# A transformer block in float32: projections of k and q moved across the border between two batches

**Trace summary.** One profiled execution on the slowest core, in us unless ns is written; L12 is line 12 of the kernel. 1 busy time (PEld: TensorE's weight loads), 2 busy tenths in 40 slices (PEclk: granted clock), 3 DMA queues, 4 the chain that ended last, 5 costly groups with the idle time before them and its releaser, 6 DMA issues.

```text
span 1007.5 us, 17044 instructions
## 1 busy us (share of the span) xinstructions
PE 976.4 (97%) x5699; PEld 369.7 (37%) x5699; DVE 874.2 (87%) x1237; ACT 698.0 (69%) x1371; POOL 648.4 (64%) x936
## 2 busy tenths in 40 slices
PE   3899999999999999999999999999999999999998
PEld 1232333343433434333343433434333343433334
DVE  7889998989999798998979899898898979889772
ACT  1267776767677676776767677676777767687784
POOL 5758486594846858486584847749485685847344
PEclk8589999999999999999999999999999999999999
DMA  5420111112011120211212011120201112010001
GB/s 168 153 87 23 58 31 58 57 38 71 21 47 57 46 68 19 69 31 58 58 39 71 19 50 56 52 63 29 73 17 58 58 45 66 22 65 21 13 14 34
DMA packets 41178, 52.44 MB, mean 52 GB/s; under 512 B 19073, under 2 KB 25858, under 8 KB 41090
## 3 DMA queue, kind: packets, MB, share of 16 engines
q1 hardware_dynamic: 40466, 50.45, 15.8%
q10 hardware_dynamic: 624, 0.89, 0.3%
HBM read 33.53 MB, written 12.57 MB: 46 GB/s over the span
## 4 chain that ended last, share of the span: by engine, by line
PE 73%; DVE 16%; issue 4%; ACT 3%; POOL 2%; DMA 1%; ACTq 0%; POOLq 0%; DVEq 0%; SPq 0%
PE cps L618 20%; PE scT L606 17%; PE sc L593 16%; DVE negm L884 10%; PE misc L560 6%; PE misc L582 5%; PE misc L568 2%; ACT probs L749 2%; PE misc L573 2%; PE misc L530 2%; DVE gt L920 1%; DVE hst L976 1%; ACT xnT L724 1%; ACT hT L737 1%; PE misc L524 1%
## 5 line engine op out<-in xcount | busy, mean ns | idle before, releaser
L749 ACT ACTIVATE probs<-scT 128x512 f32<-128x512 f32 x996 | 542.3, 596 | 229.8 <-PE scT L606 227.2
L884 DVE TENSOR_REDUCE negm<-sc 128x2 f32<-128x1024 f32 x512 | 607.0, 1214 | 91.7 <-PE sc L593 85.9
L606 PE MATMUL scT<-Q,K 75*128 75x512 bf16 x996 | 382.2, 384 | 0.0
L593 PE MATMUL sc<-K,Q 72*128 72x512 bf16 x1024 | 356.6, 387 | 9.6 <-DVE negm L884 6.5
L618 PE MATMUL cps<-probs,V 128*32 128x512 f32 x2048 | 273.6, 606 | 0.5 <-ACT probs L749 0.5
L606 PEld LDWEIGHTS scT<-Q,K 75*128 75x128 bf16 x996 | 97.4, 98 | 249.7 <-ACT probs L749 192.2
L593 PEld LDWEIGHTS sc<-K,Q 72*128 72x128 bf16 x1024 | 100.2, 99 | 101.8 <-DVE negm L884 38.3
L1141 POOL TENSOR_TENSOR hh<-gt,up 128x352 f32<-128x352 f32 x64 | 58.9, 932 | 61.0 <-DVE gt L920 54.1
L1130 POOL TENSOR_TENSOR hh<-hh,hmag 128x704 f32<-128x704 f32 x32 | 54.0, 1686 | 50.4 <-DVE hmag L839 50.4
L1092 POOL TENSOR_SCALAR mp<-negm 128x16 bf16<-128x16 f32 x64 | 18.7, 293 | 90.3 <-DVE negm L884 90.3
L618 PEld LDWEIGHTS cps<-probs,V 128*32 128x32 f32 x2048 | 40.3, 108 | 91.4 <-ACT probs L749 56.4
(11 more groups left out here) (142 smaller groups left out, 1027.8 us busy)
## 6 DMA issues: line engine op xcount, KB each, us to landing
Q<-q_scr SPq DMA_DIRECT2D x64, 288.0 KB
q_scr<-qp SPq DMA_DIRECT2D x48, 128.0 KB, 1.7
K<-k_scr SPq DMA_DIRECT2D x90, 48.0 KB
x_all<-x SPq DMA_DIRECT2D x16, 256.0 KB, 7.2
rep<-d_scr SPq DMA_DIRECT2D x16, 256.0 KB, 3.4
out<-ob SPq DMA_DIRECT2D x16, 256.0 KB, 2.0
qs<-qc SPq DMA_DIRECT2D x15, 160.0 KB, 2.3
k_scr<-kp SPq DMA_DIRECT2D x48, 32.0 KB
```

Source lines behind the costliest of these rows:

```text
L593: nc.tensor.matmul(sc[:, q % NS, :], Q[0:KC, par, h, t * P:t * P + P], K[0:KC, par, h // GH, :], start=True, stop=True).then_inc(s_sc, 1)
L606: nc.tensor.matmul(transposed(b, e), K[0:KM, par, g, c * P:c * P + P], Q[0:KM, par, GH * g + j, :], start=True, stop=True).then_inc(s_scT, 1)
L749: nc.scalar.activation(probs[:, e % NP, :], transposed(b, e), ACT.Exp, scale=SCALE).then_inc(s_exp, 1)
L884: nc.vector.tensor_reduce(negm[:, g, col:col + 2], sc[:, q % NS:q % NS + 2, :], AX.X, ALU.max, negate=True).then_inc(s_max, 1)
```

**Starting point.**

| what | value |
| --- | --- |
| time, median of 3 | 1008.18 us (1008.18 to 1008.22) |
| profiled execution | 1009.29 us, span 1007.5 us |
| busy PE / VectorE / ScalarE / GpSimd | 97% / 87% / 69% / 64% of the span |
| chain that ended last | PE 73%, DVE 16%, issue 4%, ACT 3%, POOL 2% |
| `sc` weight loads waiting for `negm` | 38.3 us in total, 70 times |
| VectorE on k and v in one batch (486.73 to 487.60) | 0.87 us |
| VectorE on q (490.64 to 491.39) | 0.75 us, after 0.54 us idle for the q matmul |
| GpSimd, one split of maxima (486.07 to 487.74) | 1.7 us |

**Task.**

```python
xn = _layernorm(x, axis=-1)
# attention
q = (xn @ Wq.T + bq).reshape(b, t, H, HD)
k = (xn @ Wk.T + bk).reshape(b, t, HKV, HD)
v = (xn @ Wv.T + bv).reshape(b, t, HKV, HD)
q = q * cos + rotate_half(q) * sin
k = k * cos + rotate_half(k) * sin
scores = jnp.einsum('bthd,bshd->btsh', q, jnp.repeat(k, G, axis=2)) * scale
probs = jax.nn.softmax(scores, axis=2)
context = jnp.einsum('btsh,bshd->bthd', probs, jnp.repeat(v, G, axis=2))
attn = context.reshape(b, t, DIM) @ Wo.T + bo
# feed-forward: fp4_linear rounds its two operands in blocks of 16
gate, y = fp4_linear(xn, w_gate), fp4_linear(xn, w_up)
ffn = fp4_linear(jax.nn.silu(gate) * y, w_down)
out = x + attn + ffn
```

**Modification.** The k, q and v projections for a batch leave slots 9, 11 and 17. k (with the v projection in the same unit) and q stand in slots 29 and 30, and the transposition of v in slot 3 of the next body. The transposition of xn moves from slot 7 to 9, the transposition of maxima from 29 to 28. In the next body, GpSimd splits k ahead of the first hidden product and turns q behind it; the quotient of x follows, and the split of q (`cut_q`) comes ahead of the split of maxima 2 and the second hidden product. SyncE's transfers are put in that order. The statistics and the root steps, which run on VectorE in the first four bodies only, are dealt out otherwise. VectorE's `hidden_scales` in slots 12 and 22 and `input_magic` in slot 8 stay where they are.

```diff
-STATS = {4: 2, 18: 2, 20: 4, 24: 6}
+STATS = ({0: 4, 2: 6}, {4: 2, 18: 2, 20: 4, 24: 7}, {4: 2, 18: 2, 20: 4, 24: 7})
 ROOT_BATCH = 3
-ROOTS = {4: 2, 10: 1, 18: 2, 20: 3, 24: 6, 29: 1, 31: 1}
-ROOT_STEPS = sum(ROOTS.values())
+ROOT_SLOTS = (4, 8, 9, 10, 12, 14, 16, 18, 20, 21, 23, 25, 26, 27, 30, 31)
+ROOT_STEPS = len(ROOT_SLOTS)
...
 UNITS = {0: ("xqT", 0, 0), 2: ("gate", 0, 0), 4: ("up", 0, 0), 5: ("mT", 0, 1),
-         6: ("gate", 0, 1), 7: ("xnT", 2, 0), 8: ("up", 0, 1), 9: ("k", 2, 0), 11: ("q", 2, 0),
-         12: ("gate", 0, 2), 13: ("mT", 0, 2), 14: ("up", 0, 2), 17: ("v", 2, 0),
-         16: ("gate", 0, 3), 18: ("up", 0, 3), 19: ("hT", -1, 0),
+         3: ("v", 1, 0), 6: ("gate", 0, 1), 8: ("up", 0, 1), 9: ("xnT", 2, 0),
+         12: ("gate", 0, 2), 13: ("mT", 0, 2), 14: ("up", 0, 2), 16: ("gate", 0, 3), 18: ("up", 0, 3), 19: ("hT", -1, 0),
          20: ("hT", -1, 1), 21: ("mT", 0, 3), 22: ("hT", -1, 2), 27: ("out", -1, 0),
-         29: ("mT", 1, 0)}
+         28: ("mT", 1, 0), 29: ("k", 2, 0), 30: ("q", 2, 0)}
...
+        if kind == "v" and db == 1:
+            on = "B" in st and i > 0
...
+    if 0 < i < NB - 1:
+        return ("q", i + 1, 0)
     return ("mT", i, 0) if i < NB else ("out", i - 2, 0)
...
-                if "B" in st:
-                    load_q(i + 1, 1 - par, 0)
-                    sp.wait_ge(s_kw, 3 * 16 * (i + 2))
-                    load_k(sp, i + 1, 1 - par, 0)
                 if "O" in st and i < NB:
                     gather_sums(sp, i - 1, 1)
-                if "B" in st:
-                    load_q(i + 1, 1 - par, 1)
+                if "B" in st and i:
+                    rotate_q(i + 1)
+                    for half in range(2):
+                        gate(sp, s_k[half], 3 * 16 * (i + 1))
+                    for j in range(3):
+                        store_k(i + 1, j)
                 if "C" in st:
                     load_max(i, par, 1)
                 if "O" in st and i < NB:
@@ -457,24 +460,22 @@
                     sp.wait_ge(s_dw, 2 * 16 * i)
                     gate(sp, s_ctxn, i - 1)
                     sp.dma_start(rep[:, :], repeated(d_scr, 0, 16, S, S, HD)).then_inc(s_rep, 16)
+                if "B" in st and i:
+                    store_q(i + 1)
                 if "B" in st:
-                    load_q(i + 1, 1 - par, 2)
-                    load_k(sp, i + 1, 1 - par, 1)
-                    load_q(i + 1, 1 - par, 3)
-                if "A" in st:
-                    rotate_q(i + 2)
+                    load_q(i + 1, 1 - par, 0)
+                    sp.wait_ge(s_kw, 3 * 16 * (i + 2))
+                    load_k(sp, i + 1, 1 - par, 0)
                 if "C" in st:
                     load_max(i, par, 2)
-                if "A" in st:
-                    for half in range(2):
-                        gate(sp, s_k[half], 3 * 16 * (i + 2))
-                    for j in range(3):
-                        store_k(i + 2, j)
+                if "B" in st:
+                    load_q(i + 1, 1 - par, 1)
+                    load_k(sp, i + 1, 1 - par, 1)
+                    load_q(i + 1, 1 - par, 2)
+                    load_q(i + 1, 1 - par, 3)
                 if "C" in st:
                     gather_sums(sp, i, 0)
                     load_max(i, par, 3)
-                if "A" in st:
-                    store_q(i + 2)
...
                 elif kind == "xnT":
-                    gate(act, ready["v"], b)
+                    gate(act, ready["q"], b)
                     nc.scalar.copy(xnT[:, :], misc[:, :]).then_inc(taken[kind], 1)
...
-                    if n % 2 and n in us and us[n][0] != "gate":
+                    if n in us and (us[n][0] == "q" or n % 2 and us[n][0] != "gate"):
                         take(us[n])
...
-            def split_q(b):
+            def turn_q(b):
                 pool.wait_ge(s_qrot, 4 * 16 * b)
                 nc.gpsimd.tensor_tensor(qc[:, :], qc[:, :], rq[:, 0, :], ALU.mult).then_inc(s_qturn, 1)
                 nc.gpsimd.tensor_tensor(qs[:, :], qs[:, :], rq[:, 1, :], ALU.mult).then_inc(s_qturn, 1)
                 pool.wait_ge(s_qturn, 2 * b)
                 nc.gpsimd.tensor_tensor(qs[:, :], qc[:, :], qs[:, :], ALU.add).then_inc(s_qadd0, 1)
+
+            def cut_q(b):
                 pool.wait_ge(s_qadd0, b + 1)
                 for j in range(3):
                     pool.wait_ge(s_qw[j], 16 * b)
...
+                if "B" in st and i:
+                    split_k(i + 1)
+                if "F" in st:
+                    hidden(i, 0, par)
+                if "B" in st and i:
+                    turn_q(i + 1)
                 if "B" in st:
                     place_v(i + 1, 1 - par)
-                if "F" in st:
-                    hidden(i, 0, par)
-                if "B" in st:
                     pool.wait_ge(s_xr, i + 2)
                     pool.wait_ge(ready["xnT"], i + 2)
                     quotient(flat(1 - par), xst, s_xv)
+                if "B" in st and i:
+                    cut_q(i + 1)
                 if "C" in st:
                     split_max(i, 2)
                 if "F" in st:
@@ -1201,8 +1208,6 @@
                 if "B" in st:
                     pool.wait_ge(s_xm, i + 2)
                     rounding(flat(1 - par), xmag[:, :], xst, s_xt, i + 1, s_xq)
-                if "A" in st:
-                    split_k(i + 2)
                 if "F" in st:
                     quotient_h(i, 0, par)
                     rounding_h(i, 0, par)
@@ -1215,8 +1220,6 @@
                 if "F" in st:
                     hidden(i, 2, par)
                     hidden(i, 3, par)
-                if "A" in st:
-                    split_q(i + 2)
                 if "F" in st:
                     quotient_h(i, 1, par)
                 if "B" in st:
```

More of the change, by code:

```diff
@@ L1042, in body @@
                         invert_deviation(2)
[L1043 to L1049, removed]
+                    if 0 <= i < 3 and n in STATS[i]:
+                        first = EARLY * TT + sum(v for j in range(i + 1) for k, v in STATS[j].items()
+                                                 if j < i or k < n)
+                        statistics(range(first, first + STATS[i][n]))
+                    if i == ROOT_BATCH and n in ROOT_SLOTS:
+                        root_step(ROOT_SLOTS.index(n))
                     if n == 2 and "A" in st and i != -1:
@@ L1259, in first_body @@
                 rounding(flat(0), xmag[:, :], xst, s_xt, 0, s_xq)
-                split_q(1)
+                turn_q(1)
+                cut_q(1)
             scale_weights()
```

**After the run.** Run time went up by 1.7%.

The changed kernel takes 1025.95 us against 1008.2 us: 1.0173 times as long, interval 1.016 to 1.0186. The profiled span went from 1007.5 to 1025.2 us.

What follows compares the result with a forecast made beforehand. TensorE was taken to bound most of a batch, VectorE slots 11 to 15. 1.72 + 0.4 = 2.1 us per batch, 27 us over 13 batches, 22 us after slack, gave 1030 us, 80% range 1002 to 1042 us.

Steps and rivals of the forecast that it cites:

- the transposition of v: Moved to slot 3 of the next body: claimed to be as long wherever it stands, so no net cost.
- the quotient of x: GpSimd, early slots: waiting for the transposition in slot 9, it should end near 487.1 instead of 484.4 us.
- the early term: Slot 12: VectorE's block maximum waits for GpSimd's hidden product and starts 0.4 us later than before.
- The late slots: Slots 29 and 30: TensorE runs without a gap, so the k, v and q projections cost their full 1.72 us.
- The early slots: Slots 11 to 15, where VectorE sets the time: removing projections and 1.6 us of VectorE work gives nothing back.
- the hidden product: GpSimd, behind the cut of q and a split of maxima: ends near 494.2 instead of 488.64 us, delaying slot 12.
- The strongest way to the other side: GpSimd clears its queue by slot 12, VectorE regains 1.6 and 0.54 us: 0.5 us faster per batch; chance of faster 0.2.

**Why the prediction's time held and its mechanism did not.**

A body is the kernel's work from slot 0 of one batch to slot 0 of the next, its second half begins at slot 16, and in a full body k and q of a later batch are projected.

**The time.** 1030 us were forecast and 1025.95 us measured, slower as forecast. Per full body the forecast sum was 2.1 us, 1.72 us late and 0.4 us early; measured were 1.21 us. That the time came this near is in part luck: the early term had a wrong reason, and terms that were left out nearly cancelled.

**The late slots: right, with two terms mis-sized.** The k and q projections in slots 29 and 30 were to cost their full 1.72 us, because TensorE has no gap there. The second half of a body grew by 1.36 us, and by 1.36 to 1.38 us in every kernel that kept them there. With the two projections put back into their old slots, and all else as changed, the second half was 29.88 us, so they cost 1.51 us. In the chain that ended last the k, v and q pieces took 0.44, 0.22 and 0.86 us there: q was 0.20 us shorter than in its old slot, for a reason that was not followed. The other 0.15 us, from 30.03 to 29.88 us, is what else left that half, the transposition of v (0.26 us on TensorE) with it. The prediction had cancelled the transposition as equally long wherever it stands.

**The early slots: right that they give next to nothing back (0.15 us), for a wrong reason.** The prediction held GpSimd's queue to blame: the quotient of x, GpSimd's product ahead of the rounding of x, was to wait for the transposition of xn in slot 9, and the hidden product behind it was to reach VectorE's block maximum of slot 12 too late, by 0.4 us. The step that failed is the quotient. It waits for the transposition of the batch one ahead, which had been made in the body before, and started 0.1 us after the reciprocal that it needs in the changed kernel. It was to end 2.7 us later in the body than before and ended 0.3 us later. The hidden product was ready 0.47 us before VectorE asked for it, and no wait arose: the block maximum began 21.94 us behind ScalarE's copy of `xqT` in slot 0 instead of 23.45 us, so 1.51 us earlier and not 0.4 us later. A version that made GpSimd's queue longer, with one of its operations cut into four, was 15 us faster than the change, not slower.

**The main cause** is that VectorE's small SBUF operations stand still while a GpSimd instruction that was issued ahead of them is under way, and that the change put both halves of that together: GpSimd's split of q and, pushed behind it, the rounding of x moved beside VectorE's exponent, scale and gate operations, while VectorE, freed from k and q, reached slot 12 earlier, just behind the start of the subtraction in that rounding. The scale operation, on 44 elements per partition, took 1.24 us there instead of 0.30 us in the kernel before and 0.19 us alone; the gate product behind it took 1.27 us instead of 0.85 us. These two, 1.36 us together, use up VectorE's lead: 1.51 us at the block maximum, it was 0.14 us at the end of the gate product, and the first half was 0.15 us shorter. The exponent pair ahead of the block maximum took 1.66 us instead of 0.85 us.

Cutting only the subtraction into quarters brought the scale operation to 0.44 us and the kernel from 1025.95 to 1010.83 us. The other two waits were not tested one by one; they are read from the durations and from the GpSimd instructions beside them. With GpSimd's work on q back in its old place, in stand-ins of the same size with 504 of 512 columns of q left out, and the projections still late, the kernel took 998.23 us; with the projections back and GpSimd's work in the new place, 1012.17 us. As a table of full bodies:

| | GpSimd's work on q late (old) | early (new) |
| --- | --- | --- |
| projections early (old) | 59.95 us | 60.30 us |
| projections late (new) | 59.43 us | 61.16 us |

One step alone gains 0.52 us, the other alone costs 0.35 us, and together they cost 1.21 us: 1.38 us more than the two added. The corners are not wholly clean: the split of k and the transposition of v stand early in all but the kernel before. The strongest way to the other side that the prediction named, 0.5 us gained per body and 1001 us in all (its terms, 1.6 and 0.54 us back against 1.72 us, make 0.42 us and 1003 us), is what the projections do when GpSimd's work on q is kept out of VectorE's way.

The Trainium skill, page "SBUF — State Buffer", section "Who interferes with whom", says that VectorE operations in a two-port mode, or with two SBUF inputs beside a GpSimd instruction that reads SBUF, contend with GpSimd for one shared port pair, an exclusive lock held for the whole instruction, so that whoever issues second fully blocks, and that `tensor_reduce` never contends on trn2. This trace agrees in both: the scale operation started 0.06 us after GpSimd's subtraction and ended 0.04 us after it, and the block maximum next to it, a `tensor_reduce` beside a GpSimd addition of 1.27 us, kept its 0.87 us.

**What the sum left out.** The statistics and root steps of the first bodies were not priced: body 0 became 2.39 us shorter, and body 3 stood 0.30 us above its neighbours instead of 2.3 us. Against that, body 14, the last with a next batch, grew by 2.36 us, and bodies 5 and 10 by a further 1.4 us each through TensorE's clock. Together these four come to 0.8 us, so they nearly cancel: 13 full bodies at 1.21 us make 15.7 us, and 1.3 us lie ahead of slot 0 of body 0, a stretch that took 48.5 to 50.3 us in the traces of all these kernels and was not followed further. That makes the 17.7 us between the two spans. That the time fell well inside the range owes something to this cancelling.

**What to carry to other kernels.**

When VectorE bounds a stretch, look at which GpSimd instruction runs beside each of its SBUF operations, before and after a move; the wait shows as a longer operation and not as idle time, so compare durations of the same line in two traces. A long GpSimd instruction held VectorE long here (1.24 us for the scale operation beside 1.26 us), and cutting the one that collides into pieces paid although its own time grew to 1.73 us. Price two moves of one change together: work taken from one engine changes when it arrives, and so what it meets.

**What had not been expected of the hardware.**

In bodies 5 and 10 of the profiled execution of the changed kernel TensorE's granted clock fell to half for some 3.3 us (381.3 to 384.6 and 688.5 to 691.8), behind the stretch in which TensorE waits for VectorE; in the other bodies, with the same waits, it did not. The windows of body 5, and of the same place in body 6 (stretch, us, busy time of PE, PEld, DVE, ACT, POOL with counts, granted clock, DMA share, GB/s):

```profile
378.00:381.00 3.00, 1.86 (x9) 0.80 (x9) 2.96 (x5) 1.37 (x3) 0.50 (x1) 1.00 0.35 115
381.00:384.00 3.00, 3.00 (x12) 0.48 (x11) 2.28 (x4) 1.75 (x4) 2.83 (x2) 0.54 0.49 167
...
443.00:446.00 3.00, 3.00 (x17) 1.05 (x16) 2.96 (x5) 2.21 (x5) 2.12 (x2) 1.00 0.40 130
```

Half is the lower of the two levels, 1.2 GHz. The context matmuls after it took 1.86 us in the chain instead of 1.00 us, and the body 62.58 us instead of 61.17 us. In the traces of the three other versions no full body showed it; why these two did was not tested. The three other executions of the changed kernel took 1025.21 to 1026.46 us and left no trace, so whether the clock fell in the same bodies there is open.

The start is the other way round: from 15 to 60 us the granted clock was 1.00 in the changed kernel and 0.60 to 0.65 in the kernel before, and yet slot 0 of body 0 came 1.3 us later in the changed one.

With the projections put back and GpSimd's new order kept, a first half of some 32 us had been expected, 2 us above the kernel before; it was 30.42 us, only 0.5 us above. A wait of this kind had no price of its own here, only one for each time of arrival: the scale operation stood still for some 0.5 us in that version and 1.1 us in the whole change.
